# Another order of small operations on three engines in a GRU and RK4 scan

## The diff under test

No operation is added or removed; 63 or 64 times each, some change places. On ScalarE, `y_kappa` and `q_third` of stage 1 go ahead of `r_tanh`, `b_drift` ahead of `z_tanh`, and `b_kept` goes from the end of the step to the next step, behind `hidden_hi`. On VectorE, the low part of half 1 goes ahead of `part` in stages 1 and 2, and in stage 3 `z_low` ahead of `part` and `z_sum` ahead of `rest`. On GpSimd, `q_step_e` goes ahead of `b_next` of stage 2, and the clip that makes `b` ahead of `h_minus_n`.

```diff
--- before.py
+++ after.py
@@ -426,11 +426,10 @@
             def times(dst, src, factor, done):
                 nc.scalar.activation(dst, src, ACT.Copy, scale=factor).then_inc(done, 1)
 
-            def old_b(t):
+            def new_b_drift(t):
 
                 act.wait_ge(b_ready, t + 1)
                 times(b_drift[:, :], b[:, :], -HALF / BETA, b_drift_ready)
-                times(b_kept[:, :], b[:, :], B_KEPT, b_kept_ready)
 
             for k in range(K):
                 split_x_hi(0, k)
@@ -438,7 +437,7 @@
                 act.wait_ge(wih_loaded[i], 16)
                 split_hi(half_of(wih_hi, i), half_of(wih_raw, i), wih_hi_ready)
             hidden_hi(0)
-            old_b(0)
+            new_b_drift(0)
             act.wait_ge(gi_bias_ready, 2)
             for i in range(2 * K):
                 act.wait_ge(whh_loaded[i], 16)
@@ -462,6 +461,7 @@
                     square(0)
                 if u < T:
                     hidden_hi(u)
+                    times(b_kept[:, :], b[:, :], B_KEPT, b_kept_ready)
                 for g in piece_of(t - 1):
                     store_gi_low(g)
                 for c, k in x_block_of(t):
@@ -474,12 +474,12 @@
                 tanh_half(t, 1, 0)
                 tanh_half(t, 1, 1)
                 square(1)
-                if u < T:
-                    gate_tanh(u, r_tanh, r_sum, r_sum_ready, r_ready, 0.5)
                 act.wait_ge(y_ready[1], t + 1)
                 times(y_kappa[:, 1, :], y[:, 1, :], KAPPA, y_kappa_ready[1])
                 act.wait_ge(q_step_e_ready, t + 1)
                 times(q_third[:, 0, :], q_step_e[:, :], 1.0 / 3, q_third_ready)
+                if u < T:
+                    gate_tanh(u, r_tanh, r_sum, r_sum_ready, r_ready, 0.5)
                 for c, k in half_x_block_of(t):
                     scale_x(c, k)
 
@@ -496,8 +496,8 @@
                 square(3)
                 if u < T:
                     gate_tanh(u, n_gate, n_sum, n_sum_ready, n_ready, 1.0)
+                    new_b_drift(u)
                     gate_tanh(u, z_tanh, z_sum, z_sum_ready, z_ready, 0.5)
-                    old_b(u)
 
         @block.vector
         def _(dve):
@@ -734,8 +734,8 @@
                 for c, k in x_block_of(t):
                     split_x_lo(c, k)
                 tanh_lo(t, 1, 0)
+                tanh_lo(t, 1, 1)
                 stage_part(t, 1)
-                tanh_lo(t, 1, 1)
                 if u < T:
                     gate_r_low(u)
                 stage_rest(t, 1)
@@ -746,8 +746,8 @@
 
                 stage_given(t, 2)
                 tanh_lo(t, 2, 0)
+                tanh_lo(t, 2, 1)
                 stage_part(t, 2)
-                tanh_lo(t, 2, 1)
                 if u < T:
                     gate_n_low(u)
                 stage_rest(t, 2)
@@ -761,12 +761,12 @@
                 tanh_lo(t, 3, 0)
                 stage_given(t, 3)
                 tanh_lo(t, 3, 1)
+                if u < T:
+                    gate_z_low(u)
                 stage_part(t, 3)
                 if u < T:
-                    gate_z_low(u)
+                    gate_z_sum(u)
                 stage_rest(t, 3)
-                if u < T:
-                    gate_z_sum(u)
                 stage_low(t, 3, 0)
                 if u < T:
                     new_h_part(u)
@@ -847,9 +847,9 @@
 
                 stage_y(t, 1)
                 subtract(q_step[:, :], q[:, 1, :], q[:, 0, :], q_step_ready)
-                stage_b(t, 2)
                 pool.wait_ge(q_step_ready, t + 1)
                 add(q_step_e[:, :], q_step[:, :], e[:, :], q_step_e_ready)
+                stage_b(t, 2)
                 if t > 0:
                     store_out(t - 1)
 
@@ -862,9 +862,9 @@
                 add(q_sum[:, :], q_third[:, 0, :], q_third[:, 1, :], q_sum_ready)
                 if u < T:
                     gate_n_sum(u)
-                    h_less_n(u)
                     pool.wait_ge(b_raw_ready, t + 1)
                     nc.gpsimd.tensor_scalar(b[:, :], b_raw[:, :], B_MIN, B_MAX, op0=ALU.max, op1=ALU.min).then_inc(b_ready, 1)
+                    h_less_n(u)
                     drive_base(u)
             store_out(T - 1)
```

## The computation

```python
# GRU over T=64 steps, hidden size 512, then x = x + h_t
r = sigmoid(i_r + h_r); z = sigmoid(i_z + h_z)     # i_* = x_t @ W_ih + b_ih, h_* = h @ W_hh + b_hh
n = tanh(i_n + r * h_n)
h = (1.0 - z) * n + z * h

# RK4 over the same steps, driven by x after the GRU; then x = x + q_t
def _derivative(q, p, drive, coupling, bias):
    i_couple = tanh(q) @ coupling.T
    dq = q - q ** 3 / 3.0 - p + drive + i_couple + bias
    dp = EPSILON * (q + ALPHA - BETA * p)
# four derivatives per step, q_next and p_next clipped to +-20
```

## Where the time went without the edit

| | |
|---|---|
| median of 3 runs | 552.72 us (552.51 to 553.43) |
| the profiled execution | 553.18 us, span 551.4 us on its slowest core (core 4) |
| cores | 548.3 to 551.4 us |
| granted TensorE clock, core 4 | 0.935 |
| TensorE matmul busy | 458.5 us (83%) |
| VectorE busy | 436.4 us (79%) |
| ScalarE busy | 326.0 us (59%) |
| GpSimd busy | 287.0 us (52%) |
| chain that ended last | GpSimd 33%, issue 23%, ScalarE 17%, VectorE 15%, TensorE 5% |

### Profiler output for the unedited kernel

How to read it: one execution, slowest core, us unless ns; L and a number is a source line. 1 busy time by engine, 2 the same in 40 slices (tenths; PEclk the granted TensorE clock), 3 DMA queues, 4 the chain that set the end, 5 groups by cost and what they waited for, 6 DMA issues and landing times.

```text
span 551.4 us, 37927 instructions; the slowest of 8 cores (548.3 to 551.4 us)
## 1 busy us (share of the span) xinstructions
PE 458.5 (83%) x14720; PEld 420.1 (76%) x14720; DVE 436.4 (79%) x3838; ACT 326.0 (59%) x2206; POOL 287.0 (52%) x1220
## 2 busy tenths in 40 slices
PE   2648889899888888989897888889898878888885
PEld 1547878788887788888887878788887778777875
DVE  3788878788888877888888878788887877787786
ACT  4666566556656665565566566556655555555553
POOL 0125555555555555555555555555555555555553
PEclk9959898999998899899999899999999898788896
DMA  8940000000000000000000000000000000000000
GB/s 204 286 127 5 5 9 5 10 5 5 9 5 10 5 9 5 4 10 5 10 4 10 4 10 5 5 10 5 9 4 10 4 5 10 6 8 7 8 4 9
DMA packets 6805, 11.94 MB, mean 22 GB/s; under 512 B 1504, under 2 KB 3552, under 8 KB 6624
## 3 DMA queue, kind: packets, MB, share of 16 engines
q1 hardware_dynamic: 6624, 9.50, 6.2%
HBM read 8.45 MB, written 1.05 MB: 17 GB/s over the span
## 4 chain that ended last, share of the span: by engine, by line
POOL 33%; issue 23%; ACT 17%; DVE 15%; PE 5%; SPq 3%; DMA 3%; POOLq 0%; DVEq 0%
ACT th L418 6%; POOL y L786 5%; POOL b_next L783 5%; POOL given_base L783 5%; PE ps_rk L256 5%; DVE low L506 3%; ACT sq L424 3%; POOL b L867 3%; POOL b_sum L783 3%; ACT ps_th L420 3%; DMA cpl_raw<-cpl_in 3%; POOL r_drift L783 3%; ACT q_third L427 3%; POOL q_step_e L783 3%; POOL h_minus_n L786 2%
## 5 line engine op out<-in xcount | busy, mean ns | idle before, releaser
L256 PE MATMUL ps_rk<-th,cpl_lo 128*128 128x32 f16 x4096 | 145.9, 178 | 63.4 <-ACT th L418 58.0
L256 PEld LDWEIGHTS ps_rk<-th,cpl_lo 128*128 128x128 f16 x4096 | 122.9, 97 | 81.2 <-ACT th L418 76.4
L256 PE MATMUL ps_rk<-th,cpl_hi 128*128 128x40 f16 x4096 | 175.3, 183 | 8.2 <-DVE unused_sums L521 0.5
L256 PEld LDWEIGHTS ps_rk<-th,cpl_hi 128*128 128x128 f16 x4096 | 136.1, 97 | 24.8 <-DVE unused_sums L521 19.4
L418 ACT ACTIVATE th<-q 128x16 f16<-128x16 f32 x384 | 78.7, 205 | 84.7 <-DVE q L506 84.7
L521 DVE CUSTOM_DVE_ANT_1 th<-ps_th,th 128x16 f16<-128x16 f32 x512 | 87.4, 171 | 46.0 <-ACT ps_th L420 43.5
L506 DVE SCALAR_TENSOR_TENSOR low<-ps_rk,rest 128x16 f32<-128x16 f32 x512 | 86.0, 174 | 9.6 <-PE ps_rk L256 1.6
L256 PE MATMUL ps_rz<-h,whh_lo 128*128 128x32 f16 x2032 | 71.7, 178 | 6.5 <-DVE gi L513 5.3
L256 PE MATMUL ps_rz<-h,whh_hi 128*128 128x40 f16 x2032 | 72.8, 181 | 0.0
L256 PEld LDWEIGHTS ps_rz<-h,whh_lo 128*128 128x128 f16 x2032 | 61.3, 97 | 6.9 <-issue 5.5
L783 POOL TENSOR_TENSOR b_next<-b,y_kappa 128x32 f32<-128x32 f32 x128 | 32.4, 253 | 64.0 <-ACT y_kappa L427 63.9
(11 more groups left out here) (94 smaller groups left out, 1018.1 us busy)
## 6 DMA issues: line engine op xcount, KB each, us to landing
wih_raw<-wih_in SPq DMA_DIRECT2D x8, 384.0 KB, 9.8
whh_raw<-whh_in SPq DMA_DIRECT2D x8, 384.0 KB, 12.2
x<-x_in SPq DMA_DIRECT2D x4, 256.0 KB, 14.0
cpl_raw<-cpl_in SPq DMA_DIRECT2D x4, 256.0 KB, 14.2
out<-x SPq DMA_DIRECT2D x16, 64.0 KB, 1.6
q<-cond_in SPq DMA_DIRECT2D x1, 16.0 KB, 9.2
q_raw<-cond_in SPq DMA_DIRECT2D x1, 16.0 KB, 9.2
h<-cond_in SPq DMA_DIRECT2D x1, 16.0 KB, 9.7
```

The costliest lines, as they stand in the source:

```text
L256: return nc.tensor.matmul(ps[:, i * W16:(i + 1) * W16 - start], weights[:, k, w_cols:w_cols + P], v16[:, k, start:W16], start=first, stop= ...
```

## Timing with the edit

Run time went down by 12.1%.

The median went from 552.62 us (551.79 to 553.43) to 485.68 us (484.39 to 486.99), each of 4 runs: a ratio of 0.8789, 95% interval 0.8762 to 0.8816. That is 66.9 us less, where 40 were forecast, and outside the range of 500 to 528 us. The slowest core of the profiled execution spans 483.9 us.

The account below looks back on a forecast made before the run. No engine was taken as full all the time: a step of 7.9 to 8.1 us is a relay. 0.40 + 0.17 + 0.10 = 0.67 us in 63 steps, 42 us, taken as 40, gave 512 us, range 500 to 528.

Parts of the forecast that it names:

- The main cause: Before stage 2's tanh: q_third waits on ScalarE for q_step_e, behind b_next, y_kappa and r_tanh; the change breaks this loop.
- the TensorE terms: Around stage 2: TensorE gets back its 0.35 us idle plus the wait for half 1's low part, 0.40 us per step.
- TensorE's idle time before stage 2: In the window holding stage 2's start TensorE works 0.45 of 0.80 us; its 0.35 us idle was expected back.
- The delay at the tanh: Stage 2: q ready near 305.45, first tanh only at 305.93; the whole 0.45 us per step was expected back.
- the earlier low part: Half 1's low part comes one operation earlier on VectorE; its saved wait is counted within the 0.40 us for TensorE.
- The step's end: End of step: 0.17 us from z_low and z_sum passing part and rest, 0.10 from e, clip and low parts starting sooner.
- the earlier e: Step's end: r_drift no longer waits; e and the clip and low parts behind it start 0.15 us sooner, 0.10 counted.
- The deduction for half clock: Whole kernel: 42 us was taken as 40, as some steps are at half clock and TensorE-bound at stage 2.

## Afterwards

### Why the gain was larger than predicted

The forecast was 40 us less and a time of 500 to 528 us; the kernel took 66.9 us less, 485.7 us.

**The main cause was predicted, with its mechanism.** Before, ScalarE could not start the tanh of stage 2 until it had done a scaled copy (`q_third`), which hung on a circle of waits through three engines: VectorE's `r_sum`, ScalarE's `r_tanh` and `y_kappa`, GpSimd's `b_next` and `q_step_e`, and back to `q_third`. With that circle opened and nothing else changed the kernel took 515.3 us against 551.8, which is 36.5 of the 66.9 us. The edit on GpSimd alone gave 516.2 us and the one on ScalarE alone 515.5 us, so either would have done.

**The step that failed is the size of the TensorE terms.** The prediction counted 0.40 us per step for the circle and for the low part of half 1 together, because it took TensorE's idle time before stage 2 (0.35 us) as nearly all that TensorE could get back. The steps at full clock, those without a stretch at the lower of TensorE's two clocks (1.2 GHz in place of 2.4), showed 0.55 us at gate n and 0.05 us in stage 2 for the circle alone, and then 0.21 us more in stage 2's high products for the low part. In the whole change gate n to stage 2 is 0.49 us shorter and stage 2's high products 0.23 us: 0.72 us where 0.40 were counted.

**The delay at the tanh was sized on a step at half clock.** The prediction put it at 0.45 us, from a step in which the tanh started 0.67 us after its q. The window from gate n to stage 2 of that step (length, busy PE, PEld, DVE, ACT, POOL, then clock, DMA) is

```profile
304.96:306.18 1.22, 1.13 (x37) 1.00 (x34) 0.59 (x5) 0.63 (x6) 0.90 (x4) 0.54 0.00 0
```

with a granted clock of 0.54: TensorE's products take longer there, so q came later against the circle (0.41 us after the start of `r_tanh`, where a step at full clock has 0.30) and was held up less. In the steps at full clock the distance was 0.82 us in the mean (0.76 in the median), and 0.20 us with the circle opened, so that 0.62 us was to be won. In 11 of the 63 steps it was about 1.06 us, because another scaled copy (`half_x`, 0.38 us) stood between `q_third` and the tanh. With a forecast of 0.45 us at the tanh, even a full return to TensorE would have been too little.

Idle time beside a pipelined matmul is too small a measure. One matmul record is about 0.18 us long, while 32 of them start within 0.80 us, one each 0.025 us. So an idle time of 0.35 us in the row means 0.35 + 0.18 - 0.025 = 0.50 us in which no matmul was started. That is what came back in the step shown: 1.30 us from gate n to stage 2 became 0.80 us. Stage 2 shows the same in its waits for the low parts: 0.26 us lost stands there as 0.08 us without a matmul (0.08 + 0.18 - 0.025 = 0.24 us by this sum), and best as a longer group, 0.80 us for 16 high products against 0.55 us. The Trainium skill, Perfetto Trace Analysis, section Tensor Engine Instruction (MATMUL, LD_WEIGHTS), says that a matmul's end in the profile is estimated from its size and not observed. The trace fits that: 32 records of about 0.18 us each lie in 0.80 us, so starts add up and busy times do not.

**A term was left out: stage 1.** The prediction gave the earlier low part a value in stage 2 only. Stage 1 had the same stall, 0.62 us for its high products, which fell to 0.40 us. The weight loads had told of it: on the slowest core 51 waits for the low part in stage 1, 8.0 us, beside 57 in stage 2, 10.1 us. With the low parts moved alone the kernel took 534.5 us against 551.8 (17.4 us), and on top of the opened circle they brought 17.8 us.

**The step's end was forecast about right.** z_low and z_sum ahead of part and rest were priced at 0.17 us and the earlier e at 0.10; measured were 0.14 us from stage 3 to the next step and 0.14 us in stage 0. No run separates the two. Some of it was given back: in the whole change gate r, gate z and the low products of stages 1 and 3 take 0.18 us more, for which the prediction had no term. The step's end alone took the kernel to 540.6 us against 551.8, 11.2 us, where 0.27 us in 63 steps would be 17. Added up for a step at full clock, the measured 1.04 us is the 0.67 forecast, 0.32 more around stage 2, 0.22 in stage 1 and 0.01 at the step's end, less the 0.18 given back.

**The deduction for half clock was not needed.** The forecast took 2 us off for steps at half clock. The granted clock rose, from 0.924-0.956 to 0.965-0.975, but that is hardly a cause: the mean of all steps lies 0.04 us above that of the full-clock steps before and 0.02 us after, so the clock makes 0.02 us of the 1.07 us per step, some 1.4 us in all. The kernel with the circle opened had the old clock (0.944 to 0.955) and 36.5 us less.

**Where the gains did not add up.** The circle (36.5), the low parts (17.4) and the step's end (11.2), each alone, sum to 65.1 us, near the 66.9 measured. Yet inside they lean on each other. Without the circle opened, 0.14 us of the low parts' 0.22 us in stage 1 was lost at the next stage, whose start hung on the circle and not on the products. With it opened that was kept (gate n to stage 2 took 0.83 us, not 1.50), but stage 2's products took 0.84 us, where the two single gains would leave 0.78, and gate z to stage 3 0.88 us, where it was 0.86 with the low parts alone and 0.81 before. The tanh of stage 2 now waits for q itself: ScalarE waits for VectorE's q in 181 places, where it was 129, and does so with the circle alone opened too. VectorE is 90% busy and makes 55% of the chain that ended last.

### What to carry to other kernels

Where engines run in the order written, look for a cheap operation that waits ahead of a critical one, follow its inputs back through all engines, and change the order at the one place where that is easiest: here either of two cuts brought 35 to 36 us, and both together 36.5. A wait that ends before the critical input is there costs next to nothing however long it is: ScalarE still waited 36.4 us for `q_step_e` in a kernel that was 35.7 us faster. To price what a matmul engine can give back, measure from first matmul to first matmul against the shortest such group elsewhere in the trace, and not by the idle time in its row: of the 0.26 us lost in stage 2 the row showed 0.08 us. And look at the granted clock of the step that a delay is read from, when most steps run at another.

### What the runs showed of the hardware that was not expected

Small VectorE operations can take 0.29 us in place of 0.19 when they start within nanoseconds of one of GpSimd's. In stage 0 the earlier end of the step moved `part` and `rest` onto the starts of GpSimd's `given_base` additions. After, slowest core (core 2):

```profile
272.58 0.24 POOL L783 TENSOR_TENSOR given_base<-e,q 128x32 f32<-128x32 f32 x1
272.58 0.30 DVE L601 SCALAR_TENSOR_TENSOR part<-sq,q 128x32 f32<-128x32 f32 x1
...
272.91 0.25 POOL L783 TENSOR_TENSOR given_base<-given_base,e 128x32 f32<-128x32 f32 x1
272.91 0.29 DVE L506 SCALAR_TENSOR_TENSOR rest<-part,e_own 128x32 f32<-128x32 f32 x1
```

Before, 0.04 us apart and 0.16 us apart, each took 0.19 us:

```profile
310.49 0.19 DVE L601 SCALAR_TENSOR_TENSOR part<-sq,q 128x32 f32<-128x32 f32 x1
...
310.53 0.27 POOL L783 TENSOR_TENSOR given_base<-e,q 128x32 f32<-128x32 f32 x1
...
310.71 0.19 DVE L506 SCALAR_TENSOR_TENSOR rest<-part,e_own 128x32 f32<-128x32 f32 x1
...
310.87 0.25 POOL L783 TENSOR_TENSOR given_base<-given_base,e 128x32 f32<-128x32 f32 x1
```

Counted over a whole core, 62 of 128 of these operations took over 0.24 us on core 2 after, the slowest with 483.9 us, and 3 of 128 on core 4, the fastest with 477.0 us; before the change it was 3 to 5 on every core. With the step's end alone changed it was 8 to 77 on the eight cores, and with the circle and the low parts but the old end of the step 2 to 5. Starting together is not enough: on core 4 after, 60 of them started within 6 ns of a GpSimd instruction and one of these was long. Over all 8 cores after, 99 of 108 were long where GpSimd had started 6 to 20 ns earlier, 13 of 207 where it started 3 to 7 ns later, and none of 363 that had no such start within 60 ns. From gate r to stage 1 it is 0.91 us on the one and 0.82 us on the other, which is 5 of the 6.9 us between them. The Trainium skill, Perfetto Trace Analysis, section Optimizing Scalar/DVE Operations, says that the two engines share a read port of the SBUF. These rows fit that in so far as only operations close to a GpSimd start grew. No run here moved the GpSimd additions alone, so the cause of the longer operations is read from the trace and not shown by an experiment, and why the cores fall into it to different degrees is open.
